# A convolution and low-rank expert kernel: the first block's transfers split, a's low parts by column groups, a down projection in two halves, and the powers' rows turned by VectorE and DMA

## What was changed

Four parts.

1. The Toeplitz block of tile 0 comes in eight transfers of 32 rows (four for each channel, each from other source partitions) in place of two of 128 rows, with a semaphore of its own.
2. The low parts of A are made by the column groups of `up` (320, 384 and 384 columns), each after tile 1's product with that group, and PE waits for one group at a time. ScalarE splits the last four pieces of A (`LATE[5:]`) after the tables of tile 3 in place of before the high part of tile 2's factors.
3. Step 2 becomes `third_step`: its gated rows are turned by PE, and the first half of `down(2)` is in it; the second half is in step 3. Before, both halves were in step 3. `arguments(4)` moves from step 1 into it. The lag of the DRAM trip of the gated rows begins at tile 3 (`LAGGED`), and the hardware loop at step 4.
4. From tile 6 (`TURNED`) on PE's `turn_in` is gone. VectorE makes the powers of tile t + 3 at the end of step t (before: those of t + 2 in its middle), turns their 32x32 blocks into `square_in`, and SP writes them to DRAM and reads them back in the turned order; the split into `in_hi` and `in_lo` reads `square_in` in place of PSUM.

```diff
+            def turn_powers(t):
+                dve.wait_ge(s_powers, t + 1)
+                if not (isinstance(t, int) and t == TURNED):
+                    dve.wait_ge(s_inlo, t - EXACT)
+                dve.transpose(out=square_in[:, :].rearrange("p (m h x) -> p m h x", m=JM, h=HT),
+                              in_=powers[:, :, 0, 0:P].rearrange("p h (m x) -> p m h x", m=JM)).then_inc(s_insquares, 1)
...
+            def send_powers(t):
+                sp.wait_ge(s_insquares, t + 1 - TURNED)
+                sp.dma_start(moved_in, square_in[:, :]).then_inc(s_inaway, 16)
+            def bring_powers(t):
+                sp.wait_ge(s_inaway, 16 * (t + 1 - TURNED))
+                for jm in range(JM):
+                    source = bass.AP(moved_in.tensor, jm * (HT * P // JM), [[HT * P, QUAD], [QUAD * HT * P, JM], [1, HT * P // JM]])
+                    sp.dma_start(square_in[jm * QUAD:(jm + 1) * QUAD, :].rearrange("r (q f) -> r q f", q=JM), source).then_inc(s_inback, 16)
...
# VectorE, step(t)
                 if prep:
-                    make_powers(t + 2)
+                    if second:
+                        make_powers(t + 2)
                     out_factors(t + 2)
...
-                    low_in(t + 2)
+                    if second:
+                        low_in(t + 2)
+                    else:
+                        low_moved_in(t + 2)
...
                     add_skip(t + 2)
-                if not second:
-                    add_rows(t - 1, 1)
+                if table:
+                    make_powers(t + 3)
+                    turn_powers(t + 3)
+                add_rows(t - 1, 1)
...
+            def low_up(n):
+                _, c0, width, _ = H_PARTS[n]
+                columns = slice(c0, c0 + width)
+                dve.wait_ge(s_whi, len(HIGH))
+                dve.wait_ge(s_up, 3 + n + 1)
+                dve.tensor_tensor(out=a_lo[:, :, columns], in0=a_in[:, :, columns], in1=a_hi[:, :, columns].bitcast(F32),
+                                  op=ALU.subtract).then_inc(s_wlo, 1)
...
# VectorE, second_step
+                low_up(0)
+                low_near(2)
                 gate_part(1, 1)
-                low_near(2)
...
-                for i in LATE[:4]:
-                    low_weights(i)
+                low_up(1)
                 for i in range(HT):
                     low_y(2, i)
                 low_x(3)
-                for i in LATE[4:]:
-                    low_weights(i)
-                arguments(4)
+                low_up(2)
...
# TensorE
+            def third_step():
+                pe.wait_ge(s_glo, 4)
+                pe.wait_ge(s_yhi, HT)
+                up(2, True, first=True)
+                pe.wait_ge(s_hg, 8)
+                turn_hg((7, 6, 5, 4)).then_inc(s_turn, 1)
+                near(3)
+                pe.wait_ge(s_hg, 9)
+                turn_hg((3, 2, 1, 0)).then_inc(s_turn, 1)
+                from_states(3)
+                down(2, 0)
+                turn_in(4)
+                kernel_row(4)
+                feed(4)
...
-                    turn_in(t + 2)
+                    if second:
+                        turn_in(t + 2)
                     kernel_row(t + 2)
...
-                if not second:
-                    down(t - 1, 1)
+                down(t - 1, 1)
...
# ScalarE, first_step
-                for i in LATE[5:]:
-                    split_weights(i)
                 high_out(2)
                 high_in(2)
                 high_x(2)
                 copy_k(2)
                 tables(3)
+                for i in LATE[5:]:
+                    split_weights(i)
...
# ScalarE, tables(t)
                 sines(t)
+                decays(t)
                 if more:
                     theta(t + 1)
-                decays(t)
...
# SyncE, first block
-            sp.dma_start(t_lo[:, 0, :].bitcast(F32), shifted_rows(0)).then_inc(s_t, 16)
+            for block, source in first_rows(0):
+                sp.dma_start(block, source).then_inc(s_t0, 16)
```

More of the change, by code:

```diff
@@ L54, in rows, with shifted_rows, first_rows @@
         return bass.AP(array.tensor, t * (HT * L) + i * L, [[H * L, B], [1, L]])
-    def shifted_rows(i):
-        row = k_sb[i * B:i * B + 1, i, :]
-        return bass.AP(row.tensor, row.offset, [[HT * KROW, 1], [1, P], [1, P]])
+    def shifted_rows(i, source=None, first=0, count=P):
+        source = i * B if source is None else source
+        row = k_sb[source:source + 1, i, first:KROW]
+        return bass.AP(row.tensor, row.offset, [[HT * KROW, 1], [1, count], [1, P]])
+    def first_rows(i):
+        return [(t_lo[q * QUAD:(q + 1) * QUAD, i, :].bitcast(F32), shifted_rows(i, i * B + 2 * q * (QUAD // 8), q * QUAD, QUAD))
+                for q in range(P // QUAD)]
     moved = nc.dram_tensor("moved", (P, ER), F32, kind="Internal").ap()
+    moved_in = nc.dram_tensor("moved_in", (P, HT * P), F32, kind="Internal").ap()
     with ExitStack() as ctx:
@@ L147, in build @@
         square_sb = sb("square_sb", [P, ER])
+        square_in = sb("square_in", [P, HT * P])
         conv_ps = [ps(f"conv_ps{i}", [P, NC * B]) for i in range(HT)]
@@ L192, in build @@
             sem(n) for n in ("s_router", "s_negmax", "s_rest", "s_exp", "s_passed", "s_scale"))
+        s_t0 = sem("s_t0")
+        s_insquares, s_inaway, s_inback = sem("s_insquares"), sem("s_inaway"), sem("s_inback")
         s_squares, s_away, s_back, s_xlast = sem("s_squares"), sem("s_away"), sem("s_back"), sem("s_xlast")
@@ L208, in build @@
         HIGH = EARLY + MIDST + LATE
-        LOOP, END = EXACT + 1, TILES - 3
+        LAGGED = EXACT + 1
+        LOOP, END = LAGGED + 1, TILES - 3
         JM = P // QUAD
+        TURNED = LAGGED + 3
         block = ctx.enter_context(nc.Block())
@@ L271, in next_rows @@
                 fetch_rows(t)
+            def send_powers(t):
[6 more added lines that the diff above has]
+                    sp.dma_start(square_in[jm * QUAD:(jm + 1) * QUAD, :].rearrange("r (q f) -> r q f", q=JM), source).then_inc(s_inback, 16)
             def move_squares(t):
-                sp.wait_ge(s_squares, t + 1 - EXACT)
+                sp.wait_ge(s_squares, t + 1 - LAGGED)
                 sp.dma_start(moved, square_sb[:, :]).then_inc(s_away, 16)
-                sp.wait_ge(s_away, 16 * (t + 1 - EXACT))
+                sp.wait_ge(s_away, 16 * (t + 1 - LAGGED))
                 for jm in range(JM):
@@ L281, in move_squares, with step @@
                     sp.dma_start(square_sb[jm * QUAD:(jm + 1) * QUAD, :].rearrange("r (q f) -> r q f", q=JM), source).then_inc(s_back, 16)
-            def step(t, prep=True, conv=True):
+            def step(t, prep=True, conv=True, table=True):
                 if prep:
@@ L289, in step @@
                     load_near(t + 2)
[L290 to L293, removed]
+                if table:
+                    send_powers(t + 3)
+                store_rows(t - 1)
+                if table:
+                    bring_powers(t + 3)
+                if conv:
+                    next_rows(t)
             load_near(2)
@@ L301, in _ @@
             next_rows(2)
-            step(EXACT)
+            next_x(4)
+            load_near(4)
+            step(LAGGED)
             with sp.Fori(LOOP, END) as t:
                 step(t)
-            step(TILES - 3)
-            step(TILES - 2, prep=False)
+            step(TILES - 3, table=False)
+            step(TILES - 2, prep=False, table=False)
             sp.wait_ge(s_near, TILES)
@@ L309, in _ @@
                 sp.dma_start(x_last[i * B:(i + 1) * B, :], rows(x, TILES - 1, i)).then_inc(s_xlast, 16)
-            step(TILES - 1, prep=False, conv=False)
+            step(TILES - 1, prep=False, conv=False, table=False)
             for n, (_, columns) in enumerate(ENDS):
@@ L367, in high_out, with high_moved_in @@
                 act.activation(o_hi[:, :, :], out_raw[:, :, :], ACT.Copy).then_inc(s_ohi, 1)
+            def high_moved_in(t):
+                act.wait_ge(s_inback, JM * 16 * (t + 1 - TURNED))
+                act.wait_ge(s_fed, HT * t)
+                act.activation(in_hi[:, :, :].rearrange("p h (q x) -> p h q x", q=JM),
+                               square_in[:, :].rearrange("p (q h x) -> p h q x", q=JM, h=HT), ACT.Copy).then_inc(s_inhi, 1)
             def high_in(t):
@@ L380, in copy_k @@
                     act.wait_ge(s_zeroed, 1)
+                elif isinstance(t, int) and t == 1:
+                    act.wait_ge(s_t0, HT * JM * 16)
                 else:
-                    act.wait_ge(s_t, HT * 16 * t)
+                    act.wait_ge(s_t, HT * 16 * (t - 1))
                 act.activation(k_sb[:, :, PAD:PAD + P], source, ACT.Copy).then_inc(s_kcopy, 1)
             def high_near(t):
-                act.wait_ge(s_t, HT * (16 * t + 16))
+                act.wait_ge(s_t, HT * 16 * t)
                 act.activation(t_hi[:, :, :], t_lo[:, :, :].bitcast(F32), ACT.Copy).then_inc(s_thi, 1)
@@ L421, in _ @@
             act.wait_ge(s_kdone, 1)
```

(90 more changed lines are left out.)

## The computation

```python
mask = (jnp.arange(Lq) < length[:, None])
u_m = u * mask[:, None, :]
K = 2.0 * jnp.einsum('hn,hnl->hl', Cs, jnp.exp(dtA[:, :, None] * jnp.arange(L))).real
y = (irfft(rfft(u_m, 2 * L) * rfft(K, 2 * L), 2 * L)[..., :L] + u_m * D[:, None]) * mask[:, None, :]
scores = y @ Wr.T                                # 64 experts
top_vals, top_idx = jax.lax.top_k(scores, 16)
G = scatter(softmax(top_vals))
h = jnp.einsum('nd,krd->nkr', y, A)              # rank 16
out = x + 2.0 * jnp.einsum('nkr,kdr->nd', h * G[:, :, None], B)
```

## Baseline

| | |
|---|---|
| time, median of 3 runs | 925.84 us (924.44 to 926.01) |
| the profiled execution's own time | 926.36 us |
| its span | 924.6 us |
| PE busy | 897.3 us (97%) |
| DVE busy | 730.6 us (79%) |
| ACT busy | 384.1 us (42%) |
| PE share of the chain that ended last | 89% |
| PE idle, 0 to 20 us / 20 to 40 us | 9.1 / 3.1 us |
| PE idle, 60 to 80 us / 80 to 100 us | 2.9 / 0.7 us |
| PE idle, 100 to 120 us / 120 to 140 us | 3.9 / 3.3 us |
| PE idle, 140 to 160 us and after | 0 |
| granted TensorE clock, 60 to 80 us / 120 to 140 us | 0.91 / 0.83 |
| start of `up` of tiles 4, 5, 6 on PE | 153.93, 181.08, 208.23 us |

### One profiled run, no edit

How to read it: one execution, slowest core, us unless ns; L and a number is a source line. 1 busy time by engine, 2 the same in 40 slices (tenths; PEclk the granted TensorE clock), 3 DMA queues, 4 the chain that set the end, 5 groups by cost and what they waited for, 6 DMA issues and landing times.

```text
span 924.6 us, 15460 instructions
## 1 busy us (share of the span) xinstructions
PE 897.3 (97%) x4580; PEld 797.2 (86%) x4580; DVE 730.6 (79%) x2453; ACT 384.1 (42%) x654; POOL 2.0 (0%) x12
## 2 busy tenths in 40 slices
PE   5989979999999999999999999999999999999998
PEld 3667868889999888999988999988899998889997
DVE  8787987889777888977888887788898778888721
ACT  5563354443445444334444333444433354442100
POOL 0000000000000000000000000000000000000000
PEclk9999989999999999999999999999999999999999
DMA  7612224333334433333433333343333434333331
GB/s 227 232 31 72 52 75 119 96 95 94 95 100 115 116 95 97 95 96 96 119 103 97 106 93 100 96 119 96 96 102 85 111 105 119 96 95 96 95 91 46
DMA packets 49025, 94.05 MB, mean 102 GB/s; under 512 B 7536, under 2 KB 30960, under 8 KB 49008
## 3 DMA queue, kind: packets, MB, share of 16 engines
q1 hardware_dynamic: 48352, 93.38, 36.6%
q10 hardware_dynamic: 656, 0.46, 0.2%
HBM read 57.64 MB, written 31.98 MB: 97 GB/s over the span
## 4 chain that ended last, share of the span: by engine, by line
PE 89%; DVE 6%; DMA 2%; ACT 1%; issue 1%; SPq 0%; ACTq 0%; DVEq 0%
PE out_ps L1114 24%; PE h_ps L1114 18%; PE out_ps L1118 12%; PE h_ps L1118 9%; PE turn_ps L1114 7%; PE turn_ps L1118 4%; PE conv_ps L1071 1%; PE conv_ps L1072 1%; PE conv_ps L1070 1%; PE conv_ps L1053 1%; PE conv_ps L1054 1%; PE conv_ps L1055 1%; PE conv_ps L1080 1%; PE conv_ps L1081 1%; PE conv_ps L1082 1%; PE h_ps L1123 1%
## 5 line engine op out<-in xcount | busy, mean ns | idle before, releaser
L1114 PE MATMUL out_ps<-b_lo,g_hi 128*128 128x512 f32 x496 | 195.3, 394 | 0.0
L1114 PE MATMUL out_ps<-b_hi,g_hi 128*128 128x512 f32 x496 | 195.2, 394 | 0.0
L1114 PE MATMUL h_ps<-a_lo,y_hi 128*128 128x384 f32 x480 | 161.4, 336 | 0.0
L1114 PE MATMUL h_ps<-a_hi,y_hi 128*128 128x384 f32 x480 | 161.3, 336 | 0.0
L1118 PE MATMUL out_ps<-b_hi,g_lo 128*128 128x512 f32 x496 | 123.0, 390 | 0.0
L871 DVE SCALAR_TENSOR_TENSOR x_in<-out_ps,gate_scale,x_in 128x512 f32<-128x512 f32 x62 | 46.3, 748 | 85.0 <-PE out_ps L1118 84.9
L1118 PEld LDWEIGHTS out_ps<-b_hi,g_lo 128*128 128x128 f32 x496 | 93.1, 188 | 20.3
L1114 PEld LDWEIGHTS out_ps<-b_lo,g_hi 128*128 128x128 f32 x496 | 93.2, 188 | 19.4
L1114 PEld LDWEIGHTS out_ps<-b_hi,g_hi 128*128 128x128 f32 x496 | 93.1, 188 | 19.0
L634 DVE SCALAR_TENSOR_TENSOR z<-swapped,step_other,part 128x64 f32<-128x64 f32 x384 | 92.4, 282 | 11.6
L627 DVE SCALAR_TENSOR_TENSOR part<-z,step_own,conv_ps 128x64 f32<-128x64 f32 x384 | 90.5, 277 | 8.6
(11 more groups left out here) (213 smaller groups left out, 1486.8 us busy)
## 6 DMA issues: line engine op xcount, KB each, us to landing
xt_in<-in_xt SPq DMA_DIRECT2D x32, 512.0 KB, 3.3
x_in<-in_x SPq DMA_DIRECT2D x62, 256.0 KB, 3.7
out<-x_in SPq DMA_DIRECT2D x62, 256.0 KB, 3.1
moved<-square_sb SPq DMA_DIRECT2D x29, 512.0 KB, 2.6
square_sb<-moved SPq DMA_DIRECT2D x116, 128.0 KB, 2.9
b_in<-in_b_t SPq DMA_DIRECT2D x8, 512.0 KB, 6.1
a_in<-in_a_t SPq DMA_DIRECT2D x8, 512.0 KB, 7.3
t_lo<-k_sb SPq DMA_DIRECT2D x63, 64.0 KB, 4.1
```

Source lines behind the costliest of these rows:

```text
L1114: pe.matmul(o, hi[:, c, :], moving[:, c, columns], start=first and c == order[0] and moving is w_hi, stop=False)
```

## Timing with the edit

The edit saved 1.5% of the run time.

The changed kernel takes 912.2 us (median of four runs, 912.11 to 912.29) against 925.91 us: a ratio of 0.9847 (95% interval 0.983 to 0.9864), 13.7 us faster. The forecast was 911.5 us.

What follows compares the result with a forecast made beforehand. The prediction took TensorE as the bound, never idling from about 126 us and idling in the first steps before. Its sum was 925.8 - 5 (loop) - 9 (first steps) - 1 (first block) + 0.7 = 911.5 us, 8 in 10 between 906 and 918.

Steps and rivals of the forecast that it cites:

- The loop: In the loop, two transposes leave TensorE's queue: 0.14 to 0.22 us saved a tile, about 5 us over 26 tiles.
- That should hide: In the loop, VectorE's powers (about 0.7 us) and small transpose fit in its 2.7 us idle before the second addition.
- The slow way named in the prediction: In the loop, powers waiting for ScalarE overrun VectorE's idle time by 0.8 us a step: about 931 us; slower: 0.05.
- ScalarE's late splits: First steps: four late pieces of A no longer precede tile 2's high factors, freeing about 3 us and some low clock.
- The low parts of A by column groups: First steps: making them by groups gives back the 1.4 us that TensorE waited before tile 2's product with A.
- Half of tile 2's down projection in step 2: Step 2: 5.5 us of work moves to where TensorE idled about 6 us for the low factors.
- new waiting: Steps 2 and 3: some 3 us lost, as VectorE's chain hardly shortens while TensorE has less to do.
- mostly go: Steps 2 to 3: the low clock (0.83) behind TensorE's idling for the low factors should mostly disappear; no separate size.
- The first block: Start of the kernel: TensorE's 3.1 us wait for tile 0's Toeplitz block shrinks by about 1 us.
- The sum of the first steps: First steps: the savings less eight added transposes (0.7 us) and some 3 us of new waiting, together about 9 us.

## Looking back

### Why the prediction was right, and where its steps were off

The kernel became 13.7 us faster (925.91 to 912.2 us); 14.3 us had been forecast, from the same two causes. TensorE bounds the kernel, and the main cause is that it idles less in the first steps and has less in its queue in the loop. In the start-up, before the product of tile 5 with A, waits were removed or filled, and with them went a part of the low clock behind them: the product of tile 5 with A starts 8.6 us earlier (172.33 against 180.92 us). In every loop step two transposes left TensorE's queue, and the period fell from 27.15 to 26.92 us, which makes the other 5.7 us. The cause is shown by putting parts back. With the powers turned by TensorE again the kernel took 917.4 us. With ScalarE's four late splits of A first again it took 916.0 us, and with both halves of tile 2's down projection in step 3 it took 915.5 us.

Point by point:

- The loop. Forecast: 0.14 to 0.22 us a tile, about 5 us. Measured: 0.23 us a step, just above the upper end. The transposes' own spacing (0.14 us) is not all they cost; the product behind them came 0.08 us sooner too once they were gone.
- "That should hide": VectorE's new work in the 2.7 us that it idled before the second addition. In the loop it hid, but for another reason than given, and this is the step of the prediction that was off. The sum counted 0.7 us for the powers and a small transpose (0.45 us as measured), which would leave 1.5 us over. That the powers wait for ScalarE was named as a way to a slower kernel and put at nothing in the sum. ScalarE changes its table between the sines and the decays, which takes 1.28 us; the wait is 2.23 us in each step, and nothing is left of the idle time. In step 4 it did not hide: the step takes 28.33 us, and 27.15 us when TensorE turns the powers again, so the new work cost 1.2 us there. With ScalarE's four angle instructions put ahead of the decays again, the kernel took 950.7 us, 38.5 us more, and TensorE waited 25 times for the low part of the Toeplitz block. VectorE's round in the changed loop, where TensorE does not hold it, is 26.62 us against TensorE's 26.92, and with the angles first it is 28.42 us. The slow way named in the prediction was thus about 0.3 us a step away; what kept it out is the reordering of the decays ahead of the angles, a three-line part of the change that the prediction did not mention.
- ScalarE's late splits. Forecast: 3 us and part of the low clock behind them. Both waits (1.33 and 1.55 us before) are gone. The granted clock in the window 65 to 70 us rose from 0.66 to 1.00, and the first column group of tile 1 took 4.47 us in place of 5.41. With the splits put back the kernel took 3.8 us more.
- The low parts of A by column groups. Forecast: the 1.4 us that TensorE waited before tile 2's product. The wait is gone. With the low parts made by loaded pieces again, the product started 1.7 us later and tile 5's 1.6 us later; the median was 914.4 us, 2.2 us higher, not surely apart from the changed kernel's.
- Half of tile 2's down projection in step 2, 5.5 us of work. The forecast was that it fills idle time, against 3 us of new waiting and 0.7 us for eight transposes. With both halves in step 3 again the kernel took 915.5 us, 3.3 us more, where tile 4's product had been 5.0 us later. The new waits are there: 1.0 us for the factors in step 3, 1.0 us for the low part of the Toeplitz block in step 4. The latter goes back to the same missed term, as VectorE had waited 2.74 us for the decays just before it. Step 4 takes 28.33 us where the later ones take 26.92.
- The low clock in step 2 to 3 should "mostly go". It went in part: in the two windows of 5 us around the start of tile 3's product it is 0.88 and 0.78 (115 to 125 us), where it had been 0.55 and 0.77 (120 to 130 us). TensorE still waits 2.4 us for tile 4's low factors just before.
- The first block. Forecast: about 1 us. Its wait fell from 3.1 to 1.5 us. A lead of 2.7 us at the first product with A (1.6 us of it the block, the rest mostly the clock behind the wait, 1.00 in place of 0.66 from 25 to 30 us) was cut to 1.5 us at tile 1's feed, where TensorE waits for the last weights of B. With two transfers again the kernel took 914.4 us, 2.2 us more by the medians and 1.1 to 1.9 us by the trace.

The sum of the first steps was forecast at 9.3 us net and measured at 8.6, the loop at 5 and measured at 5.7. The two errors cancel: 14.3 us were forecast and the two traces are 14.3 us apart. The 0.7 us between 911.5 and 912.2 us come from elsewhere, as the medians are 13.7 us apart and the profiled execution of the kernel before (926.36 us) was slower than its median. That the parts cancel is in part luck. The terms named for steps 0 to 3 come to 6.9 us (3, 1.4 and 5.5, less 3 of new waiting), so about 2 of the 9 us rested on the low clock without a size of their own. The lead at tile 4's product was 9.8 us, above the forecast, and the step after it took 1.2 us back for the wait that the sum had left at nothing.

### What to carry to other kernels

An engine that works beside the bottleneck has a round of its own: add up its work and the waits that do not come from the bottleneck, the third engine's among them, and compare that with the bottleneck's period. A lead of 1.3 us is used up once, and a round that is 1.5 us longer than the bottleneck's is paid in every step. The round can be read from the changed kernel's own trace, without an experiment, in the steps right behind a wait of the bottleneck for that engine: here 26.62 us, with 0.3 us of room. Here a reordering of three lines was worth 38.5 us once VectorE's idle time had been spent.

Work moved into an idle stretch of a start-up chain can give back less than its length, as the next stage then waits for the engine that set the pace; here 5.5 us were moved and 3.3 us gained. And what leaves the bottleneck's queue in the loop can be sized before the change from the start times of the neighbours in the timeline, not from the mean duration of the instruction (272 ns each for the transposes, 0.22 us for the pair with its effect on the next product).

### What the runs showed of the hardware

- The granted clock varies from execution to execution of the same kernel. With ScalarE's late splits of A put back ahead of tile 2's factors, three executions took 915.8 to 916.1 us at a mean clock of 0.996 and one 919.7 us at 0.993; in that one the clock was 0.50 in the window 65 to 70 us and 0.83 in the next, after 2.2 us of idle in the five before. The kernel before, with 2.5 us idle there, had 0.66 and 1.00. Only one execution of each has a trace, so where the others differed is not known.
- Eight transfers of 32 rows, each from another source partition, landed 2.1 to 2.4 us after their issue, and the last of them 2.29 us after, 4.5 us after the first was issued. Two transfers of 128 rows, each from one partition, took 4.1 and 6.07 us. The loads of weights behind them started at 20.50 us in the first case and at 18.47 us in the second.
- VectorE's turn of 128x256 took 0.45 us and no wait for the trip of those rows through DRAM shows on TensorE, VectorE or ScalarE; DMA traffic rose from 94.05 to 99.85 MB.
